# Index one-hots on two engines, and a third layer that adds onto five times x plus the first mean

**Trace summary.** The page is one execution under the profiler, slowest core; times in us unless marked ns, Lnnn a source line. Parts: engine busy times, 40 slices in busy tenths (PEclk is TensorE's granted clock), DMA queues, the critical chain, the costliest instruction groups (busy, mean ns, idle before and its releaser), DMA issues. The chain is left out here.

```text
span 2657.7 us, 61378 instructions
## 1 busy us (share of the span) xinstructions
PE 1749.1 (66%) x18555; PEld 1200.7 (45%) x18555; DVE 2108.9 (79%) x6029; ACT 1233.8 (46%) x2949; POOL 1775.6 (67%) x1491
## 2 busy tenths in 40 slices
PE   0323346763666555555388878878888888748886
PEld 0222235652344323333155655655555555536664
DVE  3988987763555588888799988889889888838887
ACT  0069229983444344444444434444444344326664
POOL 5977727776777664444158888888888888863332
PEclk9999997765666655555588898898888788969998
DMA  1034304443333444544455556555555555537785
GB/s 44 2 77 110 84 10 139 128 128 91 108 111 113 114 95 104 115 104 112 109 107 94 102 93 98 90 96 96 91 99 92 94 97 91 93 73 188 195 195 128
DMA packets 543405, 273.18 MB, mean 103 GB/s; under 512 B 350944, under 2 KB 467528, under 8 KB 543280
## 3 DMA queue, kind: packets, MB, share of 16 engines
q1 hardware_dynamic: 344428, 223.20, 31.2%
q0 software_dynamic: 87808, 22.57, 12.0%
q10 hardware_dynamic: 111044, 26.04, 5.0%
HBM read 168.13 MB, written 103.48 MB: 102 GB/s over the span
## 5 line engine op out<-in xcount | busy, mean ns | idle before, releaser
L844 PE MATMUL bank<-spread,lanes 128*128 128x128 f32 (+1 forms) x1568 | 533.5, 501 | 384.1 <-ACT lanes L980 243.0
L1644 POOL DMA_INDIRECT backward<-h_sums,h_put_src x392 | 634.2, 1618 | 138.9 <-issue 87.2
L844 PEld LDWEIGHTS bank<-spread,lanes 128*128 128x128 f32 x1568 | 356.7, 287 | 560.3 <-ACT lanes L980 385.0
L408 POOL DMA_INDIRECT ring<-in_x_dram,src_get x392 | 446.0, 1138 | 188.2 <-issue 160.9
L721 DVE TENSOR_TENSOR node_sums<-node_sums,bank 128x128 f32 (+1 forms) x784 | 277.0, 353 | 113.9 <-PE bank L844 23.7
L425 POOL DMA_INDIRECT late<-means,get_c x196 | 187.4, 956 | 175.1 <-DVE spread L703 127.2
L1634 POOL DMA_INDIRECT h_y_src<-y_rows,get_c x196 | 209.9, 1071 | 108.2 <-issue 108.2
L980 ACT ACTIVATE lanes<-off,one 128x256 f32<-128x256 f32 (+1 forms) x294 | 170.2, 579 | 205.4 <-PE bank L844 199.4
L425 POOL DMA_INDIRECT ring<-means,get_c x196 | 195.5, 997 | 72.1 <-issue 59.4
L1906 PE MATMUL bank<-h_unpack,h_s_part 128*32 128x512 bf16 x588 | 198.3, 490 | 0.0
L1913 PE MATMUL bank<-h_feat_t,w1e 128*128 128x512 f32 x196 | 122.1, 708 | 64.0 <-ACT h_feat_t L1984 63.6
(11 more groups left out here) (293 smaller groups left out, 5202.1 us busy)
## 6 DMA issues: line engine op xcount, KB each, us to landing
means<-node_sums SPq DMA_DIRECT2D x98, 256.0 KB, 2.1
backward<-zeros SPq DMA_DIRECT2D x98, 256.0 KB
h_y_win<-y_lanes SPq DMA_DIRECT2D x392, 64.0 KB
h_rows<-src_padded SPq DMA_DIRECT2D x98, 256.0 KB
node_sums<-lane_dram SPq DMA_DIRECT2D x49, 256.0 KB
y_rows<-y_out SPq DMA_DIRECT2D x49, 256.0 KB, 2.2
y_lanes<-y_out SPq DMA_DIRECT2D x49, 256.0 KB, 3.0
h_at<-place_dram SPq DMA_DIRECT2D x98, 128.0 KB
```

What stands on the lines that cost most here:

```text
L408: pool.indirect_dma_start(ring[n % RING][:, u, :], None, x, bass.IndirectOffsetOnAxis(get[SRC][:, n, u:u + 1].bitcast(U32), 0)).then_inc(g ...
L844: ins = nc.tensor.matmul(bank[h][:, u * w:(u + 1) * w], lanes[h][:, u, :], spread[h][:, u * w:(u + 1) * w], start=True, stop=True)
L1644: pool.indirect_dma_start(backward[u // 2], bass.IndirectOffsetOnAxis(ix_put[m % 2][:, u:u + 1].bitcast(U32), 0), sums[m % 2][:, u, 0:D], ...
```

**Starting point.**

| what | value |
|---|---|
| time, median of 3 runs (range) | 2664.83 us (2662.29 to 2668.99) |
| profiled execution: its own time / its span | 2660.32 us / 2657.7 us |
| busy: VectorE, GpSimd, TensorE, ScalarE | 2108.9, 1775.6, 1749.1, 1233.8 us |
| destination one-hots, L564: first to last start | 71.5 to 129.9 us |
| lookup, L616: first to last start | 154.1 to 285.5 us |
| sums of the lookup, VectorE L621, x98 | 35.0 us, 357 ns each |
| source one-hots, ScalarE L957 and L961, x98 each | 708 and 721 ns each |
| layer 1, products of L703 | from some 390 us to some 650 us |
| layer 2, products of L703 | from some 660 us to some 905 us |
| layer 3, products of L703 | from some 915 us to some 1295 us |
| differences, VectorE L697, x98 | 21.4 us, 218 ns each |
| mean, product of the norm, VectorE L737, L752, x49 each | 686 and 692 ns each |
| reciprocal, VectorE L749, x49 | 253 ns each, 18.9 us idle before them, for ScalarE's root |
| 600 to 800 us (layers 1 and 2): busy PE, DVE, POOL; PEclk | 112.0, 98.2, 143.8 us of 200; 0.60 |
| 1000 to 1200 us (layer 3): busy PE, DVE, POOL; PEclk | 105.0, 174.0, 96.4 us of 200; 0.50 |
| DMA share and traffic in layer 2 / in layer 3 | 0.36 to 0.40, 103 to 119 GB/s / 0.39 to 0.58, 85 to 132 GB/s |

**Computes.**

```python
# N = 100000 nodes, D = 32; E = 50000 edges src -> dst, sorted by dst
def _L0_gnn_ref(x, edge_index, num_layers):              # num_layers = 3
    cnt = segment_sum(ones(E), dst, N);  denom = maximum(cnt, 1.0)[:, None]
    scale = 1.0 / (num_layers + 1);      final = x * scale
    for _ in range(num_layers):
        x = segment_sum(x[src], dst, N) / denom          # mean of the incoming rows
        final = final + x * scale
    return final

x = _layernorm(x + _L0_gnn_ref(x, edge_index, 3))
x = _layernorm(x + _L1_gnn_ref(x, edge_index, edge_attr, ...))   # edge network, not touched
```

**Modification.** Of every four chunks of the index work, the fourth changes its engine: its destination one-hot goes from VectorE to ScalarE, its source one-hot from ScalarE to VectorE. One-hot buffers go from two to four. The sum of each looked-up row is made by the product's own accumulator. In layer 1 VectorE makes one of the four one-hot tiles of each chunk. During layer 2, once a group's sums are stored, VectorE overwrites them with 5x + m1, for which x and the first layer's means are loaded; three such blends are left to the start of layer 3. Layer 3 adds the mean of the gathered m1 + m2 onto that, with no difference and no blend in `centre`. `finish` of a group moves from the even chunk to the next odd one, ahead of the next `centre`.

```diff
+HOTS = 4                     # dst_hot and src_hot: HOTS buffers instead of 2
+def shared(c): return c % 4 == 3
@@ vector: destination one-hots
 for c in range(NCH):
-    hold(dve, marked, c - 1)
-    v.tensor_tensor(out=dst_hot[h], ...)
+    if shared(c):
+        continue
+    hold(dve, marked, c - HOTS + 1)
+    v.tensor_tensor(out=dst_hot[c % HOTS], ...)
@@ vector: lookup
 for c in range(NCH):
+    if shared(c + 1):
+        dve.wait_ge(rows_in[(c + 1) // 2 % 2], 16 * ((c + 1) // 4 + 1))
+        hold(dve, looked, c + 2 - HOTS)
+        v.tensor_scalar(src_hot[(c + 1) % HOTS], src_rows[(c + 1) // 2 % 2][:, (c + 1) % 2, :],
+                        lane_p, None, ALU.is_equal).then_inc(src_hot_too, 1)
     dve.wait_ge(looked, c + 1)
-    hold(dve, chosen_ready, 2 * c - 2)
+    hold(dve, chosen_ready, c - 1)
     for u in range(U):
         ins = v.scalar_tensor_tensor(out=chosen[h][:, u, :], ..., op0=ALU.is_equal, op1=ALU.mult,
+            accum_out=found[:, c * U + u:c * U + u + 1])
     ins.then_inc(chosen_ready, 1)
-    dve.wait_ge(chosen_ready, 2 * c + 1)
-    v.tensor_reduce(found[:, c * U:(c + 1) * U], chosen[h], AX, ALU.add).then_inc(chosen_ready, 1)
@@ vector: products
-if k == 2:
-    v.tensor_tensor(out=late[c % LATE], in0=late[c % LATE], in1=early(c), op=ALU.subtract).then_inc(diff_ready, 1)
-    dve.wait_ge(diff_ready, c + 1)
+if k == 0:
+    v.tensor_scalar(lanes[h][:, U - 1, :], steps[:, 0:P], -2.0,
+                    lane_at[:, c * U + U - 1:c * U + U], ALU.mult, ALU.is_equal)
@@ vector: groups
+LAST_BLENDS = NG - (NCH - 6) // 2          # 3
+def blend(g):
+    h = g % 2
+    dve.wait_ge(x_read[h], 16 * (2 * (g // 2) + 2) + 16 * (g == NG - 1))
+    dve.wait_ge(stored[g % STORES], 16 * (stores_of(g % STORES) + g // STORES + 1))
+    v.scalar_tensor_tensor(out=group_of(g), in0=x_in[h], scalar=5.0, in1=x1_in[h],
+                           op0=ALU.mult, op1=ALU.add).then_inc(blended, 1)
 def centre(g):
-    dve.wait_ge(x_read[h], ...)
     hold(dve, added, added_by(2, chunks_before(g)))
-    gchain.step(v.scalar_tensor_tensor(out=blend[h], in0=x_in[h], scalar=5.0, in1=group_of(g), ...))
-    gchain.step(v.tensor_reduce(avg, blend[h], AX, ALU.add))
+    gchain.step(v.tensor_reduce(avg, group_of(g), AX, ALU.add))
     hold(dve, y_ready, g)
     v.scalar_tensor_tensor(out=z, in0=wide(avg), scalar=-1.0 / D, in1=...).then_inc(z_ready, 1)
 for n in range(3 * NCH):
     products(n)
     if c:
         adds(n - 1)
+    if k == 1 and c >= 7 and c % 2:
+        blend((c - 7) // 2)
+    if k == 2 and c < LAST_BLENDS:
+        blend(NG - LAST_BLENDS + c)
     if k == 2 and c >= 5:
         if c % 2:
+            if c >= 7:
+                finish((c - 7) // 2)
             centre((c - 5) // 2)
-        else:
+        elif c >= 6:
             spread_of((c - 6) // 2)
-            finish((c - 6) // 2)
@@ sync
-hold(sp, off_ready, 2 * i - 2)                        # before each load of two chunks' source lanes
+hold(sp, off_ready, alone_under(2 * i - 2))
+hold(sp, src_hot_too, shared_under(2 * i - 2))
+def load_x(g):                                        # now called in layer 2, ahead of the store of group g
+    hold(sp, blended, g - 1)
+    sp.dma_start(x1_in[g % 2], by_run(means[0], g)).then_inc(x_read[g % 2], 16)
+    sp.dma_start(x_in[g % 2], by_block(x, g, N)).then_inc(x_read[g % 2], 16)
@@ scalar
+act.wait_ge(place_ready, 1)
+for c in range(NCH):                                  # destination one-hots of the shared chunks
+    if not shared(c):
+        continue
+    hold(act, dst_hot_too, shared_under(c))
+    for u in range(U):
+        ins = nc.scalar.activation(off[:, u, :], lane_no, ACT.Square, bias=lane_at[...], scale=2.0)
+    ins.then_inc(dst_off, 1)
+    act.wait_ge(dst_off, shared_under(c) + 1)
+    hold(act, marked, c - HOTS + 1)
+    nc.scalar.activation(dst_hot[c % HOTS], off, ACT.Relu, bias=one, scale=-1.0).then_inc(dst_hot_too, 1)
 for c in range(NCH):                                  # source one-hots
+    if shared(c):
+        continue
...
```

More of the change, by code:

```diff
@@ L275, in front @@
                 marks = carve([P, TILES, 3], BF16, 2)
-                dst_hot = [carve([P, U, P], BF16, 2) for _ in range(2)]
+                HOTS = 4
+                dst_hot = [carve([P, U, P], BF16, 2) for _ in range(HOTS)]
                 table_i, hi_i, lo_i = (carve([P, WORDS], I32) for _ in range(3))
@@ L279, in front @@
                 src_rows = [carve([P, 2, CE], F16, 2) for _ in range(2)]
-                off_lane, src_hot = [carve([P, CE], BF16, 2) for _ in range(2)], [carve([P, CE], BF16, 2) for _ in range(2)]
+                off_lane, src_hot = [carve([P, CE], BF16, 2) for _ in range(2)], [carve([P, CE], BF16, 2) for _ in range(HOTS)]
+                lane_p = carve([P, 1])
                 lower, ones16, zeros16 = carve([P, P], BF16, 2), carve([P, P], BF16, 2), carve([P, P], BF16, 2)
@@ L303, in front @@
                 late = [tmp(f"late{q}", [P, CW, D]) for q in range(LATE)]
-                x_in, blend, y_out = pair("x_in", [P, GB, D]), pair("blend", [P, GB, D]), pair("y_out", [P, GB, D])
+                x_in, x1_in, y_out = pair("x_in", [P, GB, D]), pair("x1_in", [P, GB, D]), pair("y_out", [P, GB, D])
                 z, sq = tmp("z", [P, GB, D]), tmp("sq", [P, GB, D])
@@ L317, in front @@
                      "place_ready", "get_ready"))
-                (dst_hot_ready, marked, table_ready, off_ready, src_hot_ready, looked, chosen_ready, act_ready, ranked,
+                (dst_hot_ready, dst_hot_too, dst_off, marked, table_ready, off_ready, src_hot_ready, src_hot_too, looked, chosen_ready, act_ready, ranked,
                  vals_ready, pick_ready, packed_ready, rel_row_ready, rel_spread, list_ready, lanes_off) = (
                      fsem(n) for n in (
-                         "dst_hot_ready", "marked", "table_ready", "off_ready", "src_hot_ready", "looked",
+                         "dst_hot_ready", "dst_hot_too", "dst_off", "marked", "table_ready", "off_ready",
+                         "src_hot_ready", "src_hot_too", "looked",
                          "chosen_ready", "act_ready", "ranked", "vals_ready", "pick_ready", "packed_ready",
@@ L329, in front @@
                 x_read, y_stored = [fsem(f"x_read{h}") for h in range(2)], [fsem(f"y_stored{h}") for h in range(2)]
-                (lanes_ready, spread_ready, summed, added, diff_ready, zeroed, z_ready, sq_ready, var_ready, rs_ready,
+                (lanes_ready, spread_ready, summed, added, blended, zeroed, z_ready, sq_ready, var_ready, rs_ready,
                  inverted, y_ready, emptied_sums, cleared, gch) = (fsem(n) for n in (
-                     "lanes_ready", "spread_ready", "summed", "added", "diff_ready", "zeroed", "z_ready", "sq_ready",
+                     "lanes_ready", "spread_ready", "summed", "added", "blended", "zeroed", "z_ready", "sq_ready",
                      "var_ready", "rs_ready", "inverted", "y_ready", "emptied_sums", "cleared", "group_chain"))
@@ L367, in by_chunk, with shared, shared_under, alone_under @@
                     return t.rearrange("p (c u) -> p c u", u=U)
+                def shared(c):
+                    return c % 4 == 3
+                def shared_under(c):
+                    return max(c, 0) // 4
+                def alone_under(c):
+                    return max(c, 0) - shared_under(c)
                 with nc.Block() as block:
@@ L390, in _ @@
                         numbers(neg_lane_no2, [[0, 1]], 0, -2)
+                        numbers(lane_p, [[0, 1]], 0, 1)
                         numbers(word_no, [[1, WORDS]])
@@ L561, in _ @@
                         for c in range(NCH):
-                            h = c % 2
-                            hold(dve, marked, c - 1)
-                            v.tensor_tensor(out=dst_hot[h], in0=lane_no[:, :].unsqueeze(1).broadcast_to([P, U, P]),
+                            if shared(c):
+                                continue
+                            hold(dve, marked, c - HOTS + 1)
+                            v.tensor_tensor(out=dst_hot[c % HOTS], in0=lane_no[:, :].unsqueeze(1).broadcast_to([P, U, P]),
                                             in1=lane[:, c, :].unsqueeze(2).broadcast_to([P, U, P]), op=ALU.is_equal
@@ L617, in _ @@
                                     out=chosen[h][:, u, :], in0=word_no, scalar=words[:, c * U + u:c * U + u + 1],
-                                    in1=bank[2 + h][:, u * WORDS:(u + 1) * WORDS], op0=ALU.is_equal, op1=ALU.mult)
+                                    in1=bank[2 + h][:, u * WORDS:(u + 1) * WORDS], op0=ALU.is_equal, op1=ALU.mult,
+                                    accum_out=found[:, c * U + u:c * U + u + 1])
                             ins.then_inc(chosen_ready, 1)
-                            dve.wait_ge(chosen_ready, 2 * c + 1)
-                            v.tensor_reduce(found[:, c * U:(c + 1) * U], chosen[h], AX, ALU.add).then_inc(chosen_ready, 1)
```

(97 more changed lines are left out.)

**After the run.** Faster: a run takes 1.5% less time than it did.

The changed kernel takes 2624.93 us (median of 4 runs, 2623.70 to 2626.91) against 2665.34 us (2662.29 to 2668.99) for the kernel before on the same chip: ratio 0.9849, 95% interval 0.9835 to 0.9863, some 40 us.

What follows compares the result with a forecast made beforehand. Three stages, each with another bound: engine work in the index stages, GpSimd's gathers in layers 1 and 2, a VectorE period then a loop in layer 3. Sum: 2665 - 21 + 5 - 30 = 2619 us, range 2588 to 2648.

Steps and rivals of the forecast that it cites:

- Destination one-hots, forecast 11 us off: Index work: with 24 of 98 one-hots on ScalarE, VectorE needs 45 us instead of 59.1; 11 us off.
- Lookup, forecast 10 us off: Lookup of 131 us: ScalarE freed of a quarter, VectorE of the sums; 10 us off, not the 30 of busy time.
- a buffer of source rows comes free only when VectorE has passed it: Lookup: doubt about the row buffers, one reason to credit 10 us and not 30.
- sums inside the products would overlap less: Lookup: doubt that sums made inside VectorE's products may overlap less, one reason to credit 10 us and not 30.
- Layer 1, forecast a pure shift: Layer 1: shifts by the index work's 21 us and gains nothing of its own.
- The reason given, that its gathers start when the index work ends: Layer 1: bound by gathers that start when the index work ends, hence the 21 us shift.
- Layer 2, forecast 5 us longer, for the traffic of its loads: Layer 2: each group also reads 512 KB beside the 512 KB it writes; 5 us added.
- the step that put the 46 blends at nothing: Layer 2: 46 blends of 0.69 us fit into VectorE's gaps, as GpSimd issues gathers back to back; nothing added.
- The forecast's way to a slower kernel: Layer 2: doubled traffic at some 140 GB/s, 7.6 us a group instead of 5.1, 120 us more, about 2735; slower 0.06.
- Layer 3, forecast 30 us off, and not 75: Layer 3: VectorE's period could fall from 7.83 to 6.2 us, but a loop closes at 7.2; 0.6 a group, 30 us.

**Why the prediction was right in the sum, and wrong in two terms.**

The changed kernel was forecast at 2619 us and took 2625, from 2665. The main cause of the measured gain is layer 3, where VectorE lost the differences, the blend and the root's wait: 31.6 us of the 37.3 us that the trace gains up to the last normed group. With the index work's part of the change alone, layer 3 kept its 374.8 us. The terms of the destination one-hots, of layer 1 and of layer 3 held, that of layer 2 came out at twice its size, and that of the lookup failed. These two misses make 14 us, both to the slow side. That the forecast was only 6 us off is in part luck: stages that it gave nothing lost 4 us, layer 3 lost 1.6 us more than forecast, and the timed medians differ by 3 us more than the traces.

- **Destination one-hots, forecast 11 us off.** Measured 10.7 us to the first product of the lookup. VectorE made its 74 chunks from 70.7 us and ScalarE its 24 from 65.6 us, and both were done at 119 us, where VectorE alone took 71.5 to 130.6. This held.
- **Lookup, forecast 10 us off. This step failed.** The lookup went from 131.4 to 130.8 us. The forecast credited 10 of the 30 us of freed work, and feared that a buffer of source rows comes free only when VectorE has passed it. A loop that it did not add up took all of the 10, and VectorE is not in it. Of the two row buffers one is read by ScalarE alone, as the fourth chunks lie in the other. When ScalarE has read this buffer's second chunk, the reload goes out; some 3.4 us later ScalarE reads the new rows, and 2.1 us after that it is through with both chunks. That makes 5.49 us for four chunks, however little ScalarE does in between. Before, ScalarE had the work of four chunks in one such turn and waited 0.1 us in all for rows. Now it has that of three, and stands 1.0 to 1.5 us in each of 22 turns, 27.3 us; the remaining 10.7 of its 38.0 us is one wait at the start of the lookup, for the first buffer that VectorE freed. The later loads that wait for VectorE came in time: ScalarE reads their rows 3.4 to 3.9 us after the load goes out, and never stands for more than 0.1 us. With three row buffers instead of two, and nothing else changed, the lookup took 99.8 us and the whole kernel 24 to 27 us less. So the 30 us that busy time offered were real, and two buffers held back nearly all of them. That sums inside the products would overlap less, the forecast's other doubt, cost next to nothing: the accumulator reads take 82 ns each, and the products start 0.19 us apart, 0.18 before. (The Trainium skill, "VectorE: DVE Perf Modes", section "Two Vector instructions with no wait between them", says that an operation that also writes out its accumulator is two instructions; the trace agrees, with 392 reads behind 392 products.)
- **Layer 1, forecast a pure shift.** 273.4 us before and 272.1 after, so what the index work wins arrives at its end. The reason given, that its gathers start when the index work ends, is not what the trace shows. They start at 30 us, and the ring, which holds half of layer 1's gathered rows, stood full for 46 us before and 72 us after when layer 1's products began. The other half waits for room in the ring, so it begins with these products, and from then on GpSimd pauses only 0.3 us between gathers. With the index work's part alone in the kernel before, 16 to 18 us reached the end (ratio 0.9941). One of four one-hot tiles moved off ScalarE brought 1.3 us at most there.
- **Layer 2, forecast 5 us longer, for the traffic of its loads.** It became 9.6 us longer. The direction was right, but the term was half of what came, and the step that put the 46 blends at nothing, since they fit into VectorE's gaps, failed. The same gathers keep GpSimd busy 201 instead of 192 us. With the blends kept and 47 of the 49 groups' loads left out it was 198 us, and the stage 5.7 us shorter in the trace, 3 us in the timed medians. So the loads explain about half, and about 4 us stayed with the blends; the split is good to 2 us, and a kernel with the loads alone was not run. The forecast's way to a slower kernel, in which the doubled traffic moves at 140 GB/s and layer 2 takes 120 us more, did not come: 197 GB/s moved.
- **Layer 3, forecast 30 us off, and not 75.** Measured 31.6 us. VectorE lost 60 us of work there (323.6 to 264.0 us busy), and half of that came out as time. The forecast was that the period of two chunks falls from 7.83 to 7.2 us and no further, since the loop of square, one-hots, matmuls, adds, finish, mean and z then closes. Its own terms add up to 7.3; the period is 7.26 us, and VectorE waits 1.22 us in each turn for the matmuls. The proof is the order: with `finish` moved back to the even chunk, out of that loop, and the same instructions on every engine, the period is 6.37 us, layer 3 takes 306.3 instead of 343.2 us, and the kernel 2581.55 us. So the change gave away some 37 us in layer 3 by moving `finish` to where it waits no more for the root (0.37 us) but stands in the loop with its 0.9 us.

**What to carry to other kernels.**

Before crediting work taken off a busy engine, follow the loops that pass through other engines in program order, and add up one turn: the smaller of the two savings is what comes out. Order on an engine that has just got slack is worth a look of its own: what stands between the arrival of the late input and the release of the next turn belongs elsewhere, even if it then waits a little. The reload of a buffer is such a loop too. From the last read to the next first read it took 3.4 us here, and with the two chunks' reads 5.5 us, which were covered only as long as the reading engine had that much to do. Work taken off the reading engine uncovers them, and two buffers may have to become three.

**What the runs showed of the hardware.**

During the destination one-hots a single gather of GpSimd lasts as long as VectorE's gapless run of one-hots, to within some 1 us. The timeline of GpSimd, first before, then after:

```profile
71.66 60.20 POOL L408 DMA_INDIRECT ring<-in_x_dram,src_get  x1 [0.30 <-issue]
```

```profile
70.89 18.79 POOL L422 DMA_INDIRECT ring<-in_x_dram,src_get  x1 [0.30 <-issue]
89.98 0.94 POOL L422 DMA_INDIRECT ring<-in_x_dram,src_get  x1 [0.30 <-issue]
```

Before, 98 one-hots on VectorE ran without a gap from 71.5 to 130.6 us, and no further gather came through for 60.2 us. After, gathers go on at 0.94 to 1.16 us while the one-hots still run, in the stretch in which VectorE has begun to wait between them for TensorE. The long gather ends at 89.68 us, about 1 us ahead of the first such gap (0.12 us, before the one-hot at 90.83), so that the gaps end the stall is likely but not shown. The four other kernels that were run, with the one-hots shared in the same way, have this one gather too, of 18.8 us each. This is where the mean of a layer 1 gather fell from 1138 to 1034 ns (392 gathers, 41 us less). It moved no end, as the ring was full when layer 1 began. The Trainium skill, "SBUF — State Buffer", section "Who interferes with whom", says that a VectorE instruction with two SBUF inputs contends with a GpSimd instruction that reads SBUF; these one-hots have two SBUF inputs, and the stall agrees with it.

Layer 2's gathers show the same on a small scale. VectorE's products and blends there have two SBUF inputs. Before and after, every gather that overlaps none of them in the timelines lasts 0.94 to 0.96 us, at a DMA share of 0.37 and of 0.86 alike, and every gather above 1.0 us, 33 of 196 before and 60 of 196 after, overlaps one.
